# Attention rows of the second shortest group clipped and lessened on ScalarE instead of VectorE

### What does this kernel compute?

```python
# x: (4, 2048, 256), 16 attention heads of 16 channels
xn = layernorm(x)
R_hat = (1 + exp(v)) / (1 + exp(v - w * abs(pos_q - pos_k)))      # per head
scores = relu(einsum('bhqd,bhkd->bhqk', q, k)) * R_hat
scores = where(causal_mask, -inf, scores)
attn = softmax(scores / sqrt(16), axis=-1)
ctx = einsum('bhqk,bhkd->bhqd', attn, val)
x + ctx @ Wo + bo + moe_lora_ffn(xn)
```

### What does the change do?

ScalarE takes over the second pass of the group q = 1. It is done there in two instructions for each row, a Relu of the row in place and later an Identity with the negated maximum as its bias; one small instruction negates four maxima at a time. They stand in ScalarE's program after the exponentials of given chunks of the same unit: the Relus after chunks 11, 13, 15 and 17, the subtractions after 19, 21, 23 and 23. VectorE skips these rows, the masks of the group and its transposes wait for ScalarE's semaphore, and `pace` counts no second pass for them. GpSimd's own work on the group q = 0 is as before, with its semaphore renamed.

```diff
--- before.py
+++ after.py
@@ -593,7 +593,7 @@
         vx = [sb(f"vx{i}", [P, QT, QW]) for i in range(2)]
         rows = [sb(f"rows{i}", [P, QUAD, (i + 1) * QUAD * P]) for i in range(NQ)]
         top = sb("row_max", [P, NTOP])
-        unused = sb("unused", [P, NTOP])
+        less_top = sb("less_top", [P, 2, QUAD])
         probs = [sb(f"probs{i}", [P, 2, CHUNK]) for i in range(NPAIR)]
         o_parts = [sb(f"o_parts{i}", [P, NQ, P]) for i in range(2)]
         o_t = [sb(f"o_t{i}", [P, QT, QW]) for i in range(2)]
@@ -613,8 +613,10 @@
         factor_in = [unit0.factor_in, sem("factor_in1")]
         vx_done = sem("vx_done")
         s_psum, scaled = sem("s_psum"), sem("s_scaled")
-        row_done, diag_done, clipped = sem("row_done"), sem("diag_done"), sem("clipped")
+        row_done, diag_done = sem("row_done"), sem("diag_done")
         t_psum, t_read = sem("t_psum"), sem("t_read")
+        negated, relu_done, clipped = sem("negated"), sem("relu_done"), sem("clipped")
+        pool_clipped = sem("pool_clipped")
         pv_done, o_done = sem("pv_done"), sem("o_done")
         inv_done, normed = sem("inv_done"), sem("normed")
         projected = sem("projected")
@@ -639,19 +641,28 @@
         first_slot = [next(s for s, x in enumerate(slots) if tiles[x[0]][0] == u) for u in range(NU)]
         last_slot = first_slot[1:] + [NS]
         last_slot = [s - 1 for s in last_slot]
-        CLIPS = 6
-        pool_clips = {n for n, (u, q, r) in enumerate(tiles) if q == 0}
-        row_done_at = {n: i + 1 for i, n in enumerate(n for n in range(len(tiles)) if n not in pool_clips)}
-        masked_at = {n: QT * u + {0: 11, 1: 16, 2: 12, 3: 4}[q] for n, (u, q, r) in enumerate(tiles) if r == QUAD - 1}
-        slot_of = {n: s for s, (n, k0, kn) in enumerate(slots)}
         first_chunk = [next(c for c, x in enumerate(chunks) if x[0] == u) for u in range(NU)]
         last_chunk = [c - 1 for c in first_chunk[1:] + [NC]]
         chunk_at = {(u, *block): c for c, (u, half, blocks) in enumerate(chunks) for block in blocks}
         last_of_half = {(u, half): c for c, (u, half, blocks) in enumerate(chunks)}
         ends_tile = lambda s: s + 1 == NS or slots[s + 1][0] != slots[s][0]
+        ACT_QUADS = (1,)
+        by_act = [n for n, (u, q, r) in enumerate(tiles) if q in ACT_QUADS]
+        clipped_at = {n: i + 1 for i, n in enumerate(by_act)}
+        CLIPS = 6
+        pool_clips = {n for n, (u, q, r) in enumerate(tiles) if q == 0}
+        row_done_at = {n: i + 1 for i, n in enumerate(n for n in range(len(tiles)) if n not in clipped_at and n not in pool_clips)}
+        masked_at = {n: QT * u + {0: 11, 1: 16, 2: 12, 3: 4}[q] for n, (u, q, r) in enumerate(tiles) if r == QUAD - 1}
+        slot_of = {n: s for s, (n, k0, kn) in enumerate(slots)}
+        relu_after, less_after = {}, {}
+        for n in by_act:
+            u, q, r = tiles[n]
+            relu_at, less_at = ((-5, -3, -1, 1), (3, 5, 7, 9)) if q == 0 else ((11, 13, 15, 17), (19, 21, 23, 23))
+            relu_after.setdefault(max(first_chunk[u] + relu_at[r], 1), []).append(n)
+            less_after.setdefault(first_chunk[u] + less_at[r], []).append(n)
         pace = [0]
         for s, (n, k0, kn) in enumerate(slots):
-            second = SECOND_WORK + (k0 + kn) // 2 if ends_tile(s) and n not in pool_clips else 0
+            second = SECOND_WORK + (k0 + kn) // 2 if ends_tile(s) and n not in clipped_at and n not in pool_clips else 0
             pace.append(pace[-1] + SLOT_WORK + kn + second)
 
         bank_at, freed_by, held_by, bank = {}, {}, {}, 0
@@ -806,13 +817,15 @@
                 s = slot_of[tile_at[u, 0, r]]
                 row = rows[0][:, r, k0:k0 + kn]
                 pool.wait_ge(scaled, s + 1)
-                nc.gpsimd.tensor_scalar(row, row, 0.0, top[:, s % NTOP:s % NTOP + 1], ALU.max, ALU.subtract).then_inc(clipped, 1)
+                nc.gpsimd.tensor_scalar(row, row, 0.0, top[:, s % NTOP:s % NTOP + 1], ALU.max, ALU.subtract).then_inc(pool_clipped, 1)
 
             def mask(u, q, r, clips=None):
                 t = QUAD * q + r
                 diag = rows[q][:, r, t * P:(t + 1) * P]
                 if q == 0:
-                    pool.wait_ge(clipped, CLIPS * u + clips)
+                    pool.wait_ge(pool_clipped, CLIPS * u + clips)
+                elif q == 1:
+                    pool.wait_ge(clipped, clipped_at[tile_at[u, q, r]])
                 else:
                     pool.wait_ge(row_done, row_done_at[tile_at[u, q, r]])
                 nc.gpsimd.affine_select(out=diag, in_=diag, compare_op=ALU.is_ge, fill=MASKED, base=0,
@@ -866,6 +879,25 @@
                     act_e.wait_ge(pv_done, 2 * (j - NPAIR) + 2)
                 read("half", (j, h), probs[j % NPAIR][:, h, :], bank_of("half", (j, h)), ACT.Exp, SM_SCALE)
 
+            def negate(n):
+                s = slot_of[n] - QUAD + 1
+                act_e.wait_ge(scaled, s + QUAD)
+                nc.scalar.activation(less_top[:, (clipped_at[n] - 1) // QUAD % 2, :], top[:, s % NTOP:s % NTOP + QUAD], ACT.Copy, scale=-1.0).then_inc(negated, 1)
+
+            def relu(n):
+                u, q, r = tiles[n]
+                row = rows[q][:, r, 0:(QUAD * q + r + 1) * P]
+                act_e.wait_ge(scaled, slot_of[n] + 1)
+                nc.scalar.activation(row, row, ACT.Relu).then_inc(relu_done, 1)
+
+            def less_max(n):
+                u, q, r = tiles[n]
+                i = clipped_at[n] - 1
+                row = rows[q][:, r, 0:(QUAD * q + r + 1) * P]
+                act_e.wait_ge(negated, i // QUAD + 1)
+                act_e.wait_ge(relu_done, i + 1)
+                nc.scalar.activation(row, row, ACT.Identity, bias=less_top[:, i // QUAD % 2, r:r + 1]).then_inc(clipped, 1)
+
             def accumulated(u, half):
                 q1, q0 = pairs[half]
                 if u >= 2 and half == 0:
@@ -895,6 +927,12 @@
                     break
                 for u, half in evac_after.get(c, ()):
                     accumulated(u, half)
+                for n in less_after.get(c, ()):
+                    less_max(n)
+                for n in relu_after.get(c, ()):
+                    relu(n)
+                    if tiles[n][2] == QUAD - 1:
+                        negate(n)
                 for u in fold_after.get(c, ()):
                     folded(u)
                 for k in ctx_after.get(c, ()):
@@ -928,7 +966,7 @@
             def less_max(s):
                 n, k0, kn = slots[s]
                 u, q, r = tiles[n]
-                if n in pool_clips:
+                if n in clipped_at or n in pool_clips:
                     return
                 row = rows[q][:, r, 0:k0 + kn]
                 dve.wait_ge(scaled, s + 1)
@@ -984,8 +1022,10 @@
                 u, half, blocks = chunks[c]
                 for q in sorted({q for q, r, k in blocks}):
                     n = tile_at[u, q, QUAD - 1]
-                    if blocks[0][2] == 0 and n in pool_clips:
-                        pe.wait_ge(clipped, CLIPS * (u + 1))
+                    if blocks[0][2] == 0 and n in clipped_at:
+                        pe.wait_ge(clipped, clipped_at[n])
+                    elif blocks[0][2] == 0 and n in pool_clips:
+                        pe.wait_ge(pool_clipped, CLIPS * (u + 1))
                     elif blocks[0][2] == 0:
                         pe.wait_ge(row_done, row_done_at[n])
                     if blocks[-1][2] >= QUAD * q:
```

### Where does the old version spend its time?

The page is one execution under the profiler, slowest core; times in us unless marked ns, Lnnn a source line. Parts: engine busy times, 40 slices in busy tenths (PEclk is TensorE's granted clock), DMA queues, the critical chain, the costliest instruction groups (busy, mean ns, idle before and its releaser), DMA issues. The chain is left out here.

```text
span 3810.2 us, 123066 instructions
## 1 busy us (share of the span) xinstructions
PE 3606.0 (95%) x51200; PEld 2270.0 (60%) x51200; DVE 2684.5 (70%) x5273; ACT 1655.2 (43%) x3138; POOL 1297.4 (34%) x1934
## 2 busy tenths in 40 slices
PE   7999999999999999989999999999899999999998
PEld 3555555555555555556666666666666666666666
DVE  4444444444444433269999999999999999999995
ACT  3222222222222222135666656666556655665565
POOL 1333333333333333323333333333333333333332
PEclk9999999999999999989999999999999999999999
DMA  3111101110111000232222222223222223222221
GB/s 104 34 33 33 33 28 33 33 33 28 32 33 33 21 31 28 64 89 68 69 69 69 69 69 79 79 76 92 64 80 73 78 68 94 67 80 80 80 78 38
DMA packets 111304, 223.33 MB, mean 59 GB/s; under 512 B 8160, under 2 KB 85472, under 8 KB 102624
## 3 DMA queue, kind: packets, MB, share of 16 engines
q1 hardware_dynamic: 110816, 216.19, 19.4%
HBM read 165.70 MB, written 50.47 MB: 57 GB/s over the span
## 5 line engine op out<-in xcount | busy, mean ns | idle before, releaser
L862 ACT ACTIVATE probs<-ps_attn 128x512 f32<-128x512 f32 x2176 | 1181.9, 595 | 799.8 <-PE ps_attn L1005 797.7
L1023 PE MATMUL ps_attn<-probs,vx 128*32 128x128 f32 x17408 | 826.0, 277 | 13.9 <-issue 11.8
L1005 PE MATMUL ps_attn<-ident,rows 64*128 64x64 f32 x17408 | 785.4, 230 | 48.0 <-ACT probs L862 30.8
L1005 PEld LDWEIGHTS ps_attn<-ident,rows 64*128 64x128 f32 x17408 | 640.1, 139 | 275.3 <-issue 162.7
L818 POOL TENSOR_SCALAR_AFFINE_SELECT rows<-rows 128x128 f32<-128x128 f32 x1024 | 339.0, 331 | 1345.6 <-DVE rows L935 1306.8
L935 DVE TENSOR_SCALAR rows<-rows,row_max 128x1664 f32<-128x1664 f32 (+11 forms) x768 | 703.4, 916 | 0.0
L238 POOL TENSOR_TENSOR silu_w<-silu,weightT 128x512 f32<-128x512 f32 x256 | 338.5, 1322 | 1067.2 <-ACT silu L312 1066.4
L441 DVE TENSOR_TENSOR act<-ps,silu_w 128x512 f32<-128x512 f32 x256 | 175.1, 688 | 641.5 <-POOL silu_w L238 641.5
L1023 PEld LDWEIGHTS ps_attn<-probs,vx 128*32 128x32 f32 x17408 | 463.3, 110 | 230.6 <-issue 23.9
L924 DVE CUSTOM_DVE_ANT_0 rows<-ps_attn,early 128x640 f32<-128x640 f32 (+7 forms) x512 | 445.0, 883 | 58.2 <-PE ps_attn L980 53.7
L924 DVE CUSTOM_DVE_ANT_0 rows<-ps_attn,factor 128x640 f32<-128x640 f32 (+7 forms) x512 | 444.9, 883 | 46.7 <-PE ps_attn L980 42.0
(11 more groups left out here) (106 smaller groups left out, 3181.1 us busy)
## 6 DMA issues: line engine op xcount, KB each, us to landing
early<-table SPq DMA_DIRECT2D x32, 1024.0 KB, 19.2
factor<-table SPq DMA_DIRECT2D x32, 1024.0 KB, 19.3
q_parts<-early SPq DMA_DIRECT2D x96, 128.0 KB
k_parts<-early SPq DMA_DIRECT2D x96, 128.0 KB
early<-q_parts SPq DMA_DIRECT2D x32, 384.0 KB
early<-k_parts SPq DMA_DIRECT2D x64, 192.0 KB
qx<-q_parts SPq DMA_DIRECT2D x32, 384.0 KB
kx<-k_parts SPq DMA_DIRECT2D x64, 192.0 KB
```

The costliest lines, as they stand in the source:

```text
L862: nc.scalar.activation(dst, src, func, scale=scale).then_inc(t_read, 1)
L1005: last[h] = nc.tensor.transpose(bank_of("half", (j, h))[:, at:at + HALF], rows[q][own, r, k * P:(k + 1) * P], ident[own, own])
L1023: last = mm(ps[a * QW:(a + 1) * QW, ACC, q * P:(q + 1) * P].rearrange("p (h c) -> p h c", h=2), vx[u % 2][:, k, :], probs_of(c, a), start= ...
```

### How fast was the old version?

| what | value |
|---|---|
| median of 3 runs | 3809.25 us (3801.29 to 3809.92) |
| the profiled execution | 3812.03 us, span 3810.2 us, granted clock 0.99 |
| PE, DVE, ACT, POOL busy, whole span | 3606.0, 2684.5, 1655.2, 1297.4 us |
| 2800 to 3200 us: PE, DVE, ACT, POOL busy in 400 us | 369.11, 371.73, 236.85, 144.41 us |
| exponential, 128x512, ScalarE (L862) | 2176 of 595 ns |
| `less_max`, VectorE (L935) | 768, mean 916 ns, 703.4 us |
| `clip`, GpSimd (L809) | 384, mean 997 ns, 383.0 us |

### Faster or slower?

Slower: a run takes 1.6% more time than it did.

The changed kernel takes 3867.9 us (median of 4 runs, 3859.94 to 3870.17) against 3807.09 us for the kernel before, measured beside it: a ratio of 1.0159, 95% interval 1.0147 to 1.0172, or 56 to 65 us slower. The forecast was 3838 us.

What follows compares the result with a forecast made beforehand. In attention TensorE and VectorE were both taken as some 92% busy. 1.2 us lost less 0.7 us won made 0.5 us a head, over 64 heads some 30 us slower: 3838 us, between 3760 and 3910 us.

Steps and rivals of the forecast that it cites:

- ScalarE's passes cost 1.8 us a head before anything is hidden: Exponentials in attention: clip pairs stretch from 1.61 to 1.8 to 2.1 us, about 1 us; double subtraction 0.8 us more.
- The 0.8 us for the double subtraction: Two subtractions at the end of the stretch, 1.9 us together, were to cost 0.8 us more a head.
- The passes take 7.0 us a head on ScalarE: ScalarE's eight passes of 0.70 to 1.01 us, 6.8 us a head, plus about 0.2 us for the negation.
- VectorE's relief is worth 0.7 us a head: VectorE loses four passes a head; half of TensorE's 1.3 us wait for its maxima was to come back.
- The new pace hides 0.6 us a head of the loss: Scores that the new pace moves into the stretch with ScalarE's passes were to hide perhaps 0.6 us a head.
- The strongest counter-case, ScalarE absorbs the passes behind score work: ScalarE, 58% busy, absorbs the passes; relief reaches all of TensorE's 1.3 us wait: 3755 us. Faster by over 0.3%: chance 0.33.
- The late handing over of the rows: Rival from the experiments: rows reach TensorE late by way of ScalarE and GpSimd's masks; no chance given.

### Why was the prediction right in direction and where its sum was off?

The main cause, as measured: ScalarE's passes stand in line with the exponentials that TensorE's transposes wait for. With these passes moved to a spare buffer that nobody reads, and everything else as changed, the kernel takes 3870.97 us, the changed kernel's 3867.9; with the passes left out altogether (the rows are then neither clipped nor lessened) it takes 3798.02. By the ratios to the kernel before (1.0172 and 0.9977) they cost 74 us, at a granted clock of 0.990 to 0.991 with them and 0.986 to 0.990 without, so rather more at one clock. TensorE's wait for exponentials is 106.0 us with the spare buffer's passes and 3.0 us with no passes; in the kernel before it was 30.8 us, in the changed one 107.7.

- **ScalarE's passes cost 1.8 us a head before anything is hidden.** With the old pace and VectorE relieved, the kernel with the passes has the ratio 1.009 and the one without them 0.9925: 63 us, or 1.0 us a head (the rows' handing over is in it). With the new pace it is 74 us, 1.2 us a head. The mechanism was right (pairs of exponentials 1.8 to 2.0 us apart instead of 1.61, and 1.22 us of waiting behind the double subtraction), and the term was too large. About 1 us of it was for the four Relus: with the Relus left out 26 us went, 0.4 us a head. The 0.8 us for the double subtraction was near: TensorE's long waits behind it are 64 us, 1.0 us a head. The two single subtractions had no term. Nor does the 1.8 us follow from its own figures: pairs of 1.8 to 2.1 us in place of 1.61 make 1.3 us in four, and the double subtraction 1.09 + 1.92 - 1.61 = 1.4 us; both were lowered without a reason that its rows show.
- **The passes take 7.0 us a head on ScalarE.** Their durations sum to 8.0 us (four at a mean of 905 ns, four at 1043 and one of 221), but neighbours overlap: ScalarE's busy time rose from 1655.2 to 2057.3 us, 6.3 us a head. The subtraction, whose bias comes from memory, takes longer than the Relu of the same shape, 1206 against 1078 ns for 1024 elements. The Trainium skill, "ScalarE: Activation LUTs", "What ACT_TABLE_LOAD costs", gives about 93 ns more for such an operand. Here it was 128 to 149 ns over the four shapes in the changed kernel; in the run without Relus the same subtractions took 82 to 111 ns more than the changed kernel's Relus, so the two agree about as far as these rows can tell.
- **VectorE's relief is worth 0.7 us a head.** By itself, with the old pace and no passes, it was 28 us (19 to 38), or 0.44 us a head: a third of TensorE's wait for VectorE came back, 94.1 to 65.8 us, where half had been counted on. VectorE's own wait for scores grew instead, from 48.1 to 113.0 us in 1000 us of the changed kernel, as had been foreseen. But the term was added to the other as if they were independent. With ScalarE's passes added to the kernel before, and no work taken from VectorE, TensorE's wait for VectorE fell by itself from 94.1 to 66.9 us. Taking VectorE's passes away then shortened TensorE's idle time ahead of the scores by only 1.7 us (80.7 to 79.0), where it had been 22.7 us without ScalarE's passes (111.2 to 88.5). In time that pair differs by about 11 us (ratios 1.0119 and 1.009, with intervals that overlap), but the second of the two also hands its rows over through ScalarE and GpSimd, so what is left of the relief isn't isolated.
- **The new pace hides 0.6 us a head of the loss.** This is the step that failed, in sign. The pace costs time: with the passes 26 us (1.0159 against 1.009 with the old pace), 0.4 us a head lost rather than 0.6 won. It does hide something where there are no passes: TensorE's wait for exponentials is 3.0 us with the new pace and 30.9 with the old. With the passes it is the other way round, 107.7 us against 79.4, and the difference lies behind the double subtraction, 64 us against 37. In one head looked at there is one slot of scores around it with the new pace where there were two with the old, so TensorE comes to the transposes earlier and waits 1.22 us, not 0.81. TensorE's busy time is also 18.7 us longer, 13.2 of it in the same 17408 products with the values (836.2 against 823.0 us). Without passes the products grow alike (842.3 against 825.7). A slot of scores cuts one batch of them more in each head: about 260 stand whole in the trace instead of 324, each busy for 0.61 us, where two halves take 0.82. What the pace costs by itself stays open: without passes it is some 20 us by the medians (3798.02 and 3781.06 us), of which about 9 go with a lower granted clock, and two profiled executions at the same clock of 0.99 have spans of 3785.8 and 3785.2 us. They were the fastest of ten with the new pace and the slowest of five with the old.
- **The sum.** By the ratios: passes +63, relief -28, pace +26 make the 60.5 us measured. The prediction had +115 (1.8 us a head), -45 and -38, which makes about +30, half of the loss: two terms too large and one with the wrong sign. Its passes less the hiding, 77 us, are close to the 74 us that the passes cost with the new pace, and that is luck, since one error covers the other. The range of 3760 to 3910 us held the time, but it reached from 47 us faster to 103 us slower, so that says little. What was read rightly is the pair that decides the direction, a delay in line with the exponentials against a relief that is mostly slack.
- **The strongest counter-case, ScalarE absorbs the passes behind score work,** fails on the place of the passes. ScalarE is 58% busy on average, but where the passes stand it had about 0.5 us free in each pair, and they take 0.74 to 1.2 us. Taking out the four Relus gives back 26 us (1.0159 to 1.0092), for 3.6 of the 8.0 us a head. Whether other places would do, above all for the second of the two subtractions that stand behind one another, wasn't run.
- **The late handing over of the rows** was a rival formed after the result, and it is ruled out with the new pace: 3870.97 us without it, 3867.9 with it. With the old pace TensorE waits 21.3 us for GpSimd's masks; what that costs in time wasn't separated.
- The functions themselves cost no reloading: the profiles of both kernels have the same 64 table loads on ScalarE, one of them in attention. The Trainium skill, "ScalarE: Activation LUTs", "Table sets: the hidden batching unit", says that relu, copy and identity are in every set; by that rule none were to be expected, and the trace agrees.

### What carries over to other kernels?

An engine that is 58% busy can have no room at the one place where work is put: read the gap between the instructions that others wait for, and compare it with the length of the new piece, here 0.5 us against 0.74 to 1.2 us. Two pieces put behind one another at one place cost most: more than half of TensorE's wait for exponentials was there. Two waits of the bounding engine on two helpers don't add up: a delay by one hides the relief of the other, so price the relief again with the new delay in place (22.7 us less idle time ahead of the scores alone, 1.7 us beside it). A schedule that is made from assumed costs is a change of its own as soon as those costs are edited; run it apart from the rest, as it was 26 of 60 us here.

### What did the runs show of the hardware?

GpSimd's masks of 128x128 took 331 ns in the mean before and 412 ns in the changed kernel (1024 each), and 330 ns in the kernel whose ScalarE passes went to a spare buffer. Single ones took 0.74 and 1.22 us. Timelines of GpSimd and then of VectorE in the changed kernel:

```profile
3006.25 0.40 POOL L846 COPY vx<-early 128x256 f32<-128x256 f32 x1
3006.60 1.22 POOL L831 TENSOR_SCALAR_AFFINE_SELECT rows<-rows 128x128 f32<-128x128 f32 x1
```

```profile
3006.25 1.42 DVE L973 TENSOR_SCALAR rows<-rows,row_max 128x1920 f32<-128x1920 f32 x1
```

The mask ends at 3007.82 us, 0.15 us after VectorE's subtraction on SBUF, which itself took 1.42 us where the same shape took 1.217 us in the kernel before; a copy of GpSimd's began together with it, so what lengthened it isn't settled. Over the span VectorE's 512 passes of this kind took 547.8 us in the changed kernel and 537.1 in the one with the spare buffer. The masks had waited for ScalarE's rows in the one and not in the other; that they so came to run beside VectorE's passes fits the rows. The Trainium skill, "GPSIMD Engine Reference", "1. Specifications", says that GpSimd shares its SBUF interfaces with VectorE, with contention when VectorE's instruction is in a 2-port mode or has two inputs in SBUF; these rows fit that, but no run here isolated it. It cost nothing that can be measured: with masks of 330 ns the kernel was no faster (3870.97 us against 3867.9).
